# One PSUM bank for the attention's small products, four for its first scores

## The edit

PSUM has eight banks here: three `psS`, two `psE`, one `psAttn`, two `psM` before; four, two, one and one after. `psS` is indexed by `u % 4` in place of `u % 3`, with one more initial credit on `maxed`. `psM` is a single bank with one semaphore `misc_free`, so each small product waits for all the copies of those before it.

```diff
         def __init__(self, base, turn, pos):
-            fixed = base if isinstance(base, int) else 0
-            self.before, self.bank = base + turn + pos, (fixed + turn + pos) % 2
-            self.prior = (base + turn + pos) // 2 if isinstance(base, int) else base // 2 + (turn + pos) // 2
+            self.before = self.prior = base + turn + pos
...
-        psS = [ctx.enter_context(nc.psum_tensor(f"psS{i}", [128, 512], fp32)) for i in range(3)]
+        psS = [ctx.enter_context(nc.psum_tensor(f"psS{i}", [128, 512], fp32)) for i in range(4)]
...
-        psM = [ctx.enter_context(nc.psum_tensor(f"psM{i}", [128, 512], fp32)) for i in range(2)]
+        psM = ctx.enter_context(nc.psum_tensor("psM", [128, 512], fp32))
...
-        misc_ready, misc_free = sem("misc_ready"), [sem(f"misc_free{i}") for i in range(2)]
+        misc_ready, misc_free = sem("misc_ready"), sem("misc_free")
...
-            eng.wait_ge(misc_free[u.bank], u.prior + 1)
+            eng.wait_ge(misc_free, u.prior + 1)
...
-                nc.tensor.matmul(psS[u % 3][0:P, 0:NTOK], Qs[par][0:KH, hd, P * qt:P * qt + P], Ks[par][0:KH, hd, :],
+                nc.tensor.matmul(psS[u % 4][0:P, 0:NTOK], Qs[par][0:KH, hd, P * qt:P * qt + P], Ks[par][0:KH, hd, :],
...
-                        if source.bank != u.bank:
-                            wait_copied(pe, source)
+                        wait_copied(pe, source)
...
-                    pe.wait_ge(misc_free[u.bank], u.prior)
+                    pe.wait_ge(misc_free, u.prior)
...
-            dve.sem_inc(maxed, 3)
+            dve.sem_inc(maxed, 4)
```

More of the change, by code:

```diff
@@ L382, in use @@
         u = Use(0, first + len(listed(False, True, True)), MISC.index(name))
-        u.before, u.prior = u.before + len(MISC) * (b - 1), u.prior + len(MISC) // 2 * (b - 1)
+        u.before = u.prior = u.before + len(MISC) * (b - 1)
         return u
@@ L602, in misc @@
             def misc(name, b, par, u, get):
-                ps = psM[u.bank]
+                ps = psM
                 def wait_sources(*uses):
                     for source in uses:
-                        if source.bank != u.bank:
-                            wait_copied(pe, source)
+                        wait_copied(pe, source)
                 if name in ("T0", "T1"):
@@ L764, in copy @@
             def copy(name, b, par, u):
-                ps = psM[u.bank]
+                ps = psM
                 wait_use(act, u)
-                free = misc_free[u.bank]
+                free = misc_free
                 if name[0] == "T":
@@ L867, in maximum @@
                 dve.wait_ge(scored, 36 * b + u + 1)
-                nc.vector.reduce_max(neg_max[par][:, qt, 4 * g + j:4 * g + j + 1], psS[u % 3][0:P, 0:NTOK], AX.X,
+                nc.vector.reduce_max(neg_max[par][:, qt, 4 * g + j:4 * g + j + 1], psS[u % 4][0:P, 0:NTOK], AX.X,
                                      negate=True).then_inc(maxed, 1)
@@ L903, in normalise @@
                 wait_use(dve, u)
-                v = psM[u.bank][0:P, 0:QT * 128].rearrange("p (t j r) -> p t j r", t=QT, j=4)
+                v = psM[0:P, 0:QT * 128].rearrange("p (t j r) -> p t j r", t=QT, j=4)
                 nc.vector.reciprocal(inv[:, :, :], v[:, :, :, HD])
@@ L908, in normalise @@
                 nc.vector.tensor_tensor(dst, v[:, :, :, 0:HD], inv[:, :, :].rearrange("p t (j o) -> p t j o", o=1)
-                                        .broadcast_to([P, QT, 4, HD]), ALU.mult).then_inc(misc_free[u.bank], 1)
+                                        .broadcast_to([P, QT, 4, HD]), ALU.mult).then_inc(misc_free, 1)
                 dve.drain().then_inc(o_ready, 1)
@@ L917, in residual @@
                     nc.vector.tensor_tensor(row[par][:, 0:2, 0:D],
-                                            psM[u.bank][0:P, 0:2 * D].rearrange("p (t d) -> p t d", t=2),
-                                            h_res[par][:, 0:2, :], ALU.add).then_inc(misc_free[u.bank], 1)
+                                            psM[0:P, 0:2 * D].rearrange("p (t d) -> p t d", t=2),
+                                            h_res[par][:, 0:2, :], ALU.add).then_inc(misc_free, 1)
                 else:
                     wait_use(dve, u)
-                    nc.vector.tensor_tensor(row[par][:, 2, 0:D], psM[u.bank][0:P, 0:D], h_res[par][:, 2, :], ALU.add)\
-                      .then_inc(misc_free[u.bank], 1)
+                    nc.vector.tensor_tensor(row[par][:, 2, 0:D], psM[0:P, 0:D], h_res[par][:, 2, :], ALU.add)\
+                      .then_inc(misc_free, 1)
             def ln2_stats(p, par):
@@ L937, in logits @@
                 wait_use(dve, u)
-                lg = psM[u.bank][0:P, 0:QT * E].rearrange("p (t e) -> p t e", e=E)
+                lg = psM[0:P, 0:QT * E].rearrange("p (t e) -> p t e", e=E)
                 nc.vector.reduce_max(lmax[:, :], lg, AX.X)
@@ L941, in logits @@
                 nc.vector.tensor_tensor(ls[:, :, :], lg, lmax[:, :].rearrange("p (t o) -> p t o", o=1)
-                                        .broadcast_to([P, QT, E]), ALU.subtract).then_inc(misc_free[u.bank], 1)
+                                        .broadcast_to([P, QT, E]), ALU.subtract).then_inc(misc_free, 1)
                 dve.drain().then_inc(ls_ready, 1)
@@ L963, in places @@
                 wait_use(dve, u)
-                psR = psM[u.bank]
+                psR = psM
                 nc.vector.tensor_tensor(place[:, :, :], psR[0:P, 0:QT * E].rearrange("p (t e) -> p t e", e=E),
```

## What the kernel has to compute

```python
h = h + _L0_attn_ref(_layernorm(h), w_qkv, b_qkv, w_out, b_out)
...
qkv = jnp.einsum('bne,fe->bnf', x_q, w_qkv) + b_qkv      # 12 heads of 16
attn = jnp.einsum('bhqd,bhkd->bhqk', q * SCALING, k) + 1.0
attn = jax.nn.softmax(attn, axis=-1)
out = jnp.einsum('bhqk,bhkd->bhqd', attn, v)
out = jnp.einsum('bne,fe->bnf', out, w_out) + b_out
...
probs = softmax(layernorm(h) @ switch_w + switch_b)      # routes for the experts
```

## The kernel as it stood

| | us |
|---|---|
| median of 3 runs (3718.45 to 3737.2) | 3725.7 |
| the profiled execution | 3734.54 |
| its span in the profile | 3732.7 |
| TensorE busy (85%) | 3155.5 |
| VectorE busy (54%) | 2019.6 |
| ScalarE busy (48%) | 1808.6 |

### Profiler output for the unedited kernel

The page is one execution under the profiler, slowest core; times in us unless marked ns, Lnnn a source line. Parts: engine busy times, 40 slices in busy tenths (PEclk is TensorE's granted clock), DMA queues, the critical chain, the costliest instruction groups (busy, mean ns, idle before and its releaser), DMA issues. The chain is left out here.

```text
span 3732.7 us, 81704 instructions
## 1 busy us (share of the span) xinstructions
PE 3155.5 (85%) x21484; PEld 2152.6 (58%) x21485; DVE 2019.6 (54%) x6775; ACT 1808.6 (48%) x5051; POOL 1322.8 (35%) x1842
## 2 busy tenths in 40 slices
PE   2999298988898999888898899989941599999999
PEld 2888155555555555555555555555521377777776
DVE  4765166666666666666666666656637433332332
ACT  0111176666666666666666666666620122222222
POOL 5567533343334333334333433333322011221112
PEclk9999599999999999999999999999965699999999
DMA  7884233232222232222322223222231033333332
GB/s 153 184 200 111 69 76 75 64 79 74 67 73 72 71 75 66 73 72 73 75 64 73 72 71 74 67 73 65 69 82 54 28 96 95 94 99 99 94 95 56
DMA packets 240133, 310.08 MB, mean 83 GB/s; under 512 B 29878, under 2 KB 194899, under 8 KB 237102
## 3 DMA queue, kind: packets, MB, share of 16 engines
q1 hardware_dynamic: 210446, 263.49, 28.2%
q0 software_dynamic: 25120, 40.46, 4.1%
q10 hardware_dynamic: 4224, 3.11, 0.4%
HBM read 224.16 MB, written 84.26 MB: 83 GB/s over the span
## 5 line engine op out<-in xcount | busy, mean ns | idle before, releaser
L868 DVE TENSOR_REDUCE neg_max<-psS 91x1 f32<-91x273 f32 x2304 | 879.2, 431 | 444.7 <-PE psS L573 268.4
L741 ACT ACTIVATE Pr<-psE 91x273 f32<-91x273 f32 x2304 | 786.8, 396 | 366.6 <-PE psE L583 268.2
L573 PE MATMUL psS<-Ks,Qs 96*91 96x273 bf16 x2304 | 554.6, 302 | 192.5 <-DVE neg_max L868 178.7
L583 PE MATMUL psE<-Qs,Ks 104*91 104x273 bf16 x2304 | 526.7, 298 | 14.7 <-ACT Pr L741 7.9
L573 PEld LDWEIGHTS psS<-Ks,Qs 96*91 96x91 bf16 x2304 | 266.9, 125 | 354.4 <-DVE neg_max L868 256.4
L1346 ACT ACTIVATE hidT<-psH,b_sb 128x256 f32<-128x256 f32 x456 | 174.5, 481 | 550.9 <-PE psH L1294 550.9
L1587 POOL DMA_INDIRECT out_rows<-res,dest x152 | 150.6, 991 | 753.9 <-DVE res L1537 728.9
L1101 POOL DMA_INDIRECT routed_rows<-row,slot x192 | 188.0, 979 | 606.6 <-DVEq L975 547.5
L593 PE MATMUL psAttn<-Pr,V 128*32 128x273 f32 x4608 | 399.8, 420 | 0.0
L1080 POOL TENSOR_TENSOR qk_r<-qk_f,parts 96x273 f32<-96x273 f32 x256 | 174.7, 682 | 566.8 <-ACT qk_f L776 566.8
L583 PEld LDWEIGHTS psE<-Qs,Ks 104*91 104x91 bf16 x2304 | 286.6, 126 | 99.8 <-ACT Pr L741 85.1
(11 more groups left out here) (219 smaller groups left out, 4863.0 us busy)
## 6 DMA issues: line engine op xcount, KB each, us to landing
qk_parts<-parts SPq DMA_DIRECT2D x256, 153.6 KB, 3.0
img<-in_x SPq DMA_DIRECT2D x28, 1344.0 KB, 20.2
w_now<-in_L_ffn_w SPq DMA_DIRECT2D x76, 384.0 KB, 3.5
Qs<-qk_parts SPq DMA_DIRECT2D x128, 153.6 KB
Qs<-qk_parts SPq DMA_DIRECT2D x192, 102.4 KB
Ks<-qk_parts SPq DMA_DIRECT2D x64, 307.1 KB
rowC<-routed_rows SPq DMA_DIRECT2D x76, 196.0 KB, 2.4
w_rest<-in_L_ffn_w SPq DMA_DIRECT2D x152, 96.0 KB, 3.4
```

Of the source, the lines that this page charges most:

```text
L573: nc.tensor.matmul(psS[u % 3][0:P, 0:NTOK], Qs[par][0:KH, hd, P * qt:P * qt + P], Ks[par][0:KH, hd, :], start=True, stop=True).then_inc(sc ...
L583: nc.tensor.matmul(psE[u % 2][0:P, 0:NTOK], Ks[par][0:SHIFTED, 4 * g + j, P * kt:P * kt + P], Qs[par][0:SHIFTED, 4 * g + j, :], start=True ...
L741: nc.scalar.activation(Pr[u % 12][0:P, :], psE[u % 2][0:P, 0:NTOK], ACT.Exp).then_inc(exped, 1)
L868: nc.vector.reduce_max(neg_max[par][:, qt, 4 * g + j:4 * g + j + 1], psS[u % 3][0:P, 0:NTOK], AX.X, negate=True).then_inc(maxed, 1)
```

## A guess before measuring

TensorE sets the pace in the attention: 6.3 us of new waits minus 2.7 us saved is at most 3.6 us a sequence, likely 3, some 190 us over 62 sequences; 3915 us predicted, range 3800 to 4030.

## Measured

Change in run time: +18.4%.

The kernel after takes 4410.84 us (median of four runs, 4409.47 to 4417.13) beside 3724.83 us before (median of four too): a ratio of 1.184 with an interval of 1.1807 to 1.1873. The prediction said 3915 us, at most 4030.

The account below looks back on a forecast made before the run.

Parts of the forecast that it names:

- the sum: TensorE waits in small products, 1.8 + 1.9 + 0.8 + 1.8 = 6.3 us a sequence, part hidden by ScalarE or VectorE.
- The seven named pairs: TensorE: V0/V1, ON0/ON1, T0/T1, Q0/OUT0, Q1/OUT1, N0/K0, X0/X1; second waits until first is copied out; 6.3 us a sequence.
- the first half of K (K0): Small product K0 behind N0: waits for VectorE to finish statistics, their sums and the normalisation; an estimate of 1.9 us.
- the second transpose of the normalised output (ON1): Small product ON1 behind ON0: waits for one copy of 0.39 us, with a hand-over of about 0.6 us.
- the credit: Fourth score bank removes most TensorE waits for VectorE's maxima (L573), 3.1 us a sequence: say 2.7 us saved.
- The opposite side: VectorE's late maxima limit, new stalls move into that waiting, fourth bank saves half of 64 x 3.1 us: 3630 us; faster 0.08.

## Looking back

### Why the prediction was wrong

The prediction was 3915 us: seven pairs of small products would wait 6.3 us a sequence for the copy between them, the fourth score bank would give back 2.7 us, net about 3 us, some 190 us in all. The kernel took 4410.84 us, 686 us more than before, or 10.7 us in each of 64 sequences. The direction was right; the size was out by more than three times.

**The main cause, as measured.** With one bank each small product on TensorE must wait until ScalarE or VectorE has copied out the one before. This order alone makes the loss: with the two small banks and three score banks of before, and only the waits added, the kernel took 4417.1 us, a ratio of 1.1837 beside 1.184 for the change. The order costs twice, in idle time at the hand-overs and in TensorE's clock, which falls behind them. The Trainium skill, page "Perfetto Trace Analysis", section "Matmuls", says that independent groups of products should rotate through PSUM banks so that the copying of one overlaps the next. The traces agree: TensorE's idle time in the attention went from 3.9 to 9.0 us a sequence.

**The step that failed: the sum took TensorE's products to keep their length.** It added up idle time only. The trace after has two halves of nearly the same size in the 10.8 us by which a sequence grew: 5.1 us more idle time, and 5.7 us by which the same products took longer (32.0 to 37.7 us). The granted clock from 1200 to 2400 us went from 0.96 to 0.85, with 362 us at half clock (1.2 GHz) in 66 pieces, in place of 97 us in 16. In one case TensorE waited 1.61 us, to 2048.02, for a reader of the one bank, and from 2050 its clock was at half. The Trainium skill, page "TensorE: Matmul & The Clock Gate", section "A second HAM failure mode: psum-queue depth-cycling", tells of a kernel whose short idle times between groups of products, as it cycles through PSUM banks, make the clock swing between its two levels. The trace agrees: no wait listed for TensorE in these 1200 us is longer than 1.9 us, and the clock fell 66 times.

**What the clock is worth by itself.** With one small bank, three score banks and the waits filled by products that nobody reads, the clock was 0.98, the real products were back at 31.4 us a sequence, and the time fell from 4374.8 to 4197.8 us though TensorE did more. That 177 us is 28% of that kernel's loss of 640 us (against 3735.0 us before, in the same rounds). It is less than the 5.7 us a sequence suggest, as idle time and fillers were 11.8 us a sequence in place of 8.8 us idle. Most likely, though not shown by itself, a faster TensorE comes to each hand-over earlier and waits longer there; part of it was waited for the maxima, which took 43.5 us of the 1200 in place of 16.6.

**The second step that failed: the hand-overs were counted too few.** The seven named pairs, neighbours in TensorE's order, waited 144.6 us in 25.7 sequences, 5.6 us each sequence against 6.3 foreseen. They were rightly found, but two of their prices were off and partly cancel: 1.3 us, not 1.9, for the first half of K (K0) behind the transposed attention output, and 1.0 us, not 0.6, for the second transpose of the normalised output (ON1). An output projection behind Q waited 0.8 us and the second part of V 0.7, near the 0.9 and 0.8 foreseen. Left out were the routing ranks (RK) behind the transposed attention output that VectorE normalises, 39.4 us or 1.5 us a sequence, the second costliest wait of the trace; the transposes of the attention output behind the shift's copy, 15.7 us; and the first transpose for the routing (X0) behind the second half of K, 7.3 us. Together they are 2.4 us a sequence. At nearly full clock more is waited: with one small bank, three score banks and 10 filling products a sequence the clock was 0.97, the fillers (4.8 us) and the waits at small products that remained (4.4 us) came to 9.2 us a sequence, the maxima were waited for 1.5 us, and the kernel took 4214.7 us, about 490 us above the kernel before. So the sum's idle time alone, without the clock, was also more than twice too small.

**The fourth score bank: the wait went, the credit did not come.** Waits of TensorE for VectorE's maxima fell from 102.3 to 1.6 us in the 1200 us, as foreseen. But with one small bank and only three score banks they fell to 16.6 us as well, and that kernel took 4374.8 us, no more than the change. TensorE's stalls elsewhere give VectorE the time. What the fourth bank let TensorE skip came back in part as 11.8 us of waits, up to 1.9 us long, at the product that moves the shift (L642), which needs the same maxima: over the whole run it waited 29.3 us for VectorE with four score banks, and 0.7 us with three.

**The opposite side.** The strongest way to a faster kernel was that late maxima are the real limit and the stalls only move into them, which gave 3630 us. Some of that happens, and only some: with two waits alone added to the kernel before, those of K0 and RK for the normalisation ahead of them, 3.3 us of waits a sequence took 1.9 us away from the waits for maxima, and the kernel was still 201 us slower (3936.5 us against 3735.0 in the same rounds).

### What to carry to other kernels

Before a buffer is taken from a set that an engine uses in turn, list every neighbour in that engine's order that would then wait for the reader between, across slots and not only within one, and read each wait up to the end of what the reader does first. When the engine is TensorE, do not stop at the sum of idle time: look at the granted clock in the same microseconds, since products after short waits can run at half clock, as they did here, mostly close to waits of 1.2 to 1.6 us. Here that was half of the growth in the trace, though the clock given back by fillers returned only 177 of 640 us. And a wait that another change leaves behind is not to be credited in full, since a stall put in elsewhere may already have removed it.

### What the runs showed that was not expected

Giving TensorE useless work made the kernel with one small bank and three score banks faster: 17 products of constants a sequence, 7.2 us of its time, took 177 us off. 10 of them kept the clock at 0.97 nearly as well.

No wait in the list of TensorE's waits in the 1200 us after was longer than 1.9 us, and still the clock fell 66 times. The longest wait about a fall is mostly a single one of 1.2 to 1.6 us: that of RK in 21 of the 66, of K0 in 20, of ON1 in 17. Of the 26 waits of RK, 21 had a fall close behind them.

With 17 fillers a sequence one wait for the maxima stays, 43.5 us in the 1200 us, and the pieces of half clock that remain come in step with it, mostly 85 to 89 us apart: two sequences, one trip of the loop (2 x 43.2 us). Before the change they came mostly every 71 or 72 us, again two sequences. VectorE has idle time ahead of its maxima for which the profile shows no releaser, up to 4.7 us at once. Its waits before, 1200 to 2400 us:

```profile
DVE neg_max L868 <- issue: 100.3, 175, 4.7
```

What holds VectorE up, and whether it is the turn of the loop, was not tried.
